# The last own tile's values projected behind the transposes of its keys

## What was changed

In the last own tile TensorE no longer projects the values between the first two query heads and the transposes. It projects them behind the transposes of that tile's keys, at the end of the stretch. ScalarE and VectorE copy and split them last, too. The last tile's transposed keys go to banks 6 and 7, which served its key projection, and no longer to 4 and 5, which the values use. The sums of squares of heads 0, 1 and 2 stand behind the transposes of the keys before, behind head 2 and behind head 3. The first group waits for the values' copies before the next group's queries write bank 5.

```diff
-        KEY_BANKS = (..., (KV0, KV1), (GATE, UP))
+        KEY_BANKS = (..., (KV0, KV1), (KV0, KV1))
...
# ScalarE
                 if t == TT - 1:
                     for h in range(2):
                         query_out(0, h, Q0_BANK[h])
-                values_hi(z, own_values(0, t), (GATE, UP))
+                else:
+                    values_hi(z, own_values(0, t), (GATE, UP))
                 norm_keys(z, z % 2)
                 keys_hi(z - 1, key_tile(0, z - 1), KEY_BANKS[t + 1])
             for h in range(2, GROUP):
                 query_out(0, h, Q0_BANK[h])
             keys_hi(z, key_tile(0, z), KEY_BANKS[TT + 1])
+            values_hi(z, own_values(0, TT - 1), (GATE, UP))
...
# TensorE
                     for h in range(2):
                         project_queries(h, Q0_BANK[h])
-                    sum_squares(0, 0)
-
-                pe.wait_ge(v_hi, 2 * z)
-                pe.wait_ge(v_split, 2 * z)
-                project_values(z, own_rows(t), (GATE, UP))
-                if t == TT - 1:
-                    sum_squares(0, 1)
                     pe.wait_ge(k_copied, 2 * z + 2)
+                if t < TT - 1:
+                    pe.wait_ge(v_hi, 2 * z)
+                    pe.wait_ge(v_split, 2 * z)
+                    project_values(z, own_rows(t), (GATE, UP))
                 transpose_keys(z - 1, KEY_BANKS[t + 1], (z - 1) % 2)
+            sum_squares(0, 0)
             for h in range(2, GROUP):
 
                 queries_read(h - 1)
                 project_queries(h, Q0_BANK[h])
-            sum_squares(0, 2)
-
-            pe.wait_ge(v_hi, 2 * z + 2)
-            pe.wait_ge(v_split, 2 * z + 2)
+                sum_squares(0, h - 1)
+
+            pe.wait_ge(k_hi, 2 * z)
+            pe.wait_ge(k_split, 2 * z)
             transpose_keys(z, KEY_BANKS[TT + 1], z % 2)
+            pe.wait_ge(v_hi, 2 * z)
+            pe.wait_ge(v_split, 2 * z)
+            project_values(z, own_rows(TT - 1), (GATE, UP))
             for done in (k_hi, k_split):
                 pe.wait_ge(done, 2 * (CT + TT))
...
                     if first and n == 1:
+
+                        pe.wait_ge(v_hi, 2 * (CT + TT))
+                        pe.wait_ge(v_split, 2 * (CT + TT))
                         next_queries(1, 0, range(2))
                         next_queries(1, 0, (2,))
...
# VectorE
                 if t == TT - 1:
                     for h in range(2):
                         query_lo(0, h, Q0_BANK[h])
-                values_lo(z, own_values(0, t), own_values(1, t), (GATE, UP))
+                else:
+                    values_lo(z, own_values(0, t), own_values(1, t), (GATE, UP))
                 keys_lo(z - 1, key_tile(0, z - 1), key_tile(1, z - 1), KEY_BANKS[t + 1])
             run(query_rms(0, 0))
             for h in range(2, GROUP):
                 query_lo(0, h, Q0_BANK[h])
             keys_lo(z, key_tile(0, z), key_tile(1, z), KEY_BANKS[TT + 1])
+            values_lo(z, own_values(0, TT - 1), own_values(1, TT - 1), (GATE, UP))
```

More of the change, by code:

```diff
@@ L215, in bass_xattn_ffn_two_layers @@
         SUMSQ = psum[:, KEYS:KEYS + GROUP * TT]
-        KEY_BANKS = ((bank[0], bank[1]), (bank[2], bank[3]), (bank[0], bank[1]), (bank[2], bank[3]), (KV0, KV1), (GATE, UP))
+        KEY_BANKS = ((bank[0], bank[1]), (bank[2], bank[3]), (bank[0], bank[1]), (bank[2], bank[3]), (KV0, KV1), (KV0, KV1))
         VALUE_BANKS = ((bank[2], bank[3]), (KV0, KV1), (GATE, UP), (KV0, KV1), (bank[0], bank[1]), (bank[2], bank[3]), (KV0, KV1), (KV0, KV1))
```

## The computation

```python
x = x + _L0_xattn_ref(_layernorm(x), ctx_4096, ...)      # quantised x1 @ x2
x = x + _L0_ffn_ref(_layernorm(x), ...)                  # NF4 weights, silu(g) * u
x = x + _L1_xattn_ref(_layernorm(x), ctx_4096, ...)
x = x + _L1_ffn_ref(_layernorm(x), ...)                  # 16 experts, top 2, and a shared one

def _L1_xattn_ref(latents, context, Wq, Wk, Wv, Wo, q_norm_w, k_norm_w):
    kv = jnp.concatenate([context, latents], axis=1)
    q = (latents @ Wq).reshape(bsz, q_len, HEADS, HEAD_DIM).transpose(0, 2, 1, 3)
    k = (kv @ Wk).reshape(bsz, kv_len, KV_HEADS, HEAD_DIM).transpose(0, 2, 1, 3)
    v = (kv @ Wv).reshape(bsz, kv_len, KV_HEADS, HEAD_DIM).transpose(0, 2, 1, 3)
    q = rms_norm(q, q_norm_w)
    k = rms_norm(k, k_norm_w)
    scores = jnp.einsum('bhgqd,bhkd->bhgqk', qg, k) * scale
    probs = jax.nn.softmax(scores)
    out = jnp.einsum('bhgqk,bhkd->bhgqd', probs, v)
    return out @ Wo
```

## Where the time went without the edit

| | before |
|---|---|
| median of 3 runs (lowest to highest) | 977.19 us (975.2 to 981.34) |
| profiled execution, its own time | 980.71 us |
| its span in the profile | 978.6 us |
| TensorE matmuls busy | 898.5 us (92%) |
| VectorE busy | 764.0 us (78%) |
| ScalarE busy | 636.3 us (65%) |
| GpSimd busy | 220.3 us (23%) |
| mean granted TensorE clock | 0.982 |

### Profiler output for the unedited kernel

One profiled execution on the slowest core, in us unless ns is written; L12 is line 12 of the kernel. 1 busy time (PEld: TensorE's weight loads), 2 busy tenths in 40 slices (PEclk: granted clock), 3 DMA queues, 4 the chain that ended last, 5 costly groups with the idle time before them and its releaser, 6 DMA issues.

```text
span 978.6 us, 14227 instructions
## 1 busy us (share of the span) xinstructions
PE 898.5 (92%) x4247; PEld 425.5 (43%) x4248; DVE 764.0 (78%) x1366; ACT 636.3 (65%) x936; POOL 220.3 (23%) x147
## 2 busy tenths in 40 slices
PE   2998999999999968899999999999998978999998
PEld 1443444444445423454444445454544434434443
DVE  7998798989675474788788887888888875777776
ACT  6764898788357567777777787777777725333331
POOL 0000000000000015444545445454545520000000
PEclk9999999999999998999999999999999998999999
DMA  8523333432201017887777767876679861222301
GB/s 329 174 79 91 103 102 92 129 97 64 76 0 65 1 24 153 168 160 134 166 143 147 167 128 158 171 156 135 123 146 181 154 193 65 97 97 96 109 20 44
DMA packets 222212, 115.86 MB, mean 118 GB/s; under 512 B 203232, under 2 KB 203232, under 8 KB 222176
## 3 DMA queue, kind: packets, MB, share of 16 engines
q1 hardware_dynamic: 222176, 115.41, 49.8%
HBM read 64.01 MB, written 1.05 MB: 66 GB/s over the span
## 4 chain that ended last, share of the span: by engine, by line
issue 59%; POOL 20%; PE 17%; DVE 2%; ACT 1%; DMA 0%; POOLq 0%; SPq 0%; DVEq 0%; ACTq 0%
POOL arena L437 20%; PE psum L750 17%; ACT arena L443 1%; DMA arena<-wo 0%; DVE arena L1433 0%; DVE arena L1524 0%; POOLq L436 0%; DVE arena L1155 0%; SPq L372 0%; ACT arena L683 0%; DVE arena L1366 0%; DVE row_max L1406 0%; DVE bn L1138 0%; DVE arena L1425 0%; DVE arena L1533 0%
## 5 line engine op out<-in xcount | busy, mean ns | idle before, releaser
L750 PE MATMUL psum<-arena 128*128 128x512 f16 x2640 | 603.7, 382 | 30.6 <-DVE arena L1360 9.5
L750 PEld LDWEIGHTS psum<-arena 128*128 128x128 f16 (+1 forms) x2640 | 255.5, 98 | 345.4 <-issue 50.7
L437 POOL TENSOR_TENSOR arena<-arena 128x768 f16<-128x768 f32 x128 | 218.7, 1709 | 568.5 <-ACT arena L443 568.5
L443 ACT ACTIVATE arena<-arena 128x768 f16<-128x768 f32 (+2 forms) x220 | 193.4, 899 | 101.4 <-DVE arena L1530 72.5
L683 ACT ACTIVATE arena<-psum,neg_max,rq_now 128x768 f32<-128x768 f32 x128 | 126.9, 991 | 86.8 <-DVE neg_max L1415 85.0
L1406 DVE TENSOR_REDUCE row_max<-psum 128x1 f32<-128x768 f32 x128 | 122.1, 954 | 54.8 <-PE psum L975 54.1
L1186 DVE SCALAR_TENSOR_TENSOR arena<-arena 128x768 f32<-128x768 f32 x168 | 148.5, 952 | 12.6 <-ACT arena L504 12.5
L974 PE MATMUL psum<-arena 128*128 (+1 forms) x384 | 134.9, 386 | 3.2 <-ACT arena L683 3.0
L504 ACT ACTIVATE arena<-arena,curve_b 128x1536 f32<-128x1536 int32 (+1 forms) x84 | 127.5, 1566 | 3.4 <-DVE arena L1186 2.7
L443 ACT ACTIVATE arena<-psum 128x512 f16<-128x512 f32 (+3 forms) x126 | 72.2, 585 | 74.7 <-PE psum L750 63.7
L975 PE MATMUL psum<-arena 128*128 (+1 forms) x384 | 106.2, 277 | 0.0
(11 more groups left out here) (125 smaller groups left out, 548.9 us busy)
## 6 DMA issues: line engine op xcount, KB each, us to landing
arena<-experts SPq DMA_DIRECT2D x20, 768.0 KB, 4.3
arena<-codes SPq DMA_DIRECT2D x14, 768.0 KB, 5.9
arena<-absmax SPq DMA_DIRECT2D x28, 384.0 KB, 5.0
arena<-wq SPq DMA_DIRECT2D x8, 1024.0 KB, 6.2
arena<-wo SPq DMA_DIRECT2D x16, 512.0 KB, 4.6
arena<-ctx_t SPq DMA_DIRECT2D x2, 1024.0 KB, 10.7
arena<-wv SPq DMA_DIRECT2D x2, 1024.0 KB, 12.7
arena<-ctx SPq DMA_DIRECT2D x2, 1024.0 KB, 15.0
```

The lines of the kernel that those rows point to most:

```text
L437: pool.tensor_tensor(lo, probs[n % 2], hi, ALU.subtract).then_inc(probs_split, 1)
L443: nc.scalar.activation(o, i, ACT.Copy, scale=scale).then_inc(done, 1)
L750: m = nc.tensor.matmul(o, lhs(a, k), rhs(b, k), start=first and n == 0, stop=last and n == total - 1)
```

## On the chip

Faster: a run takes 0.5% less time than it did.

The kernel with the change takes 971.82 us (median of 20 runs, 968.57 to 975.95), the one before 976.98 us (median of 20 runs, 971.84 to 981.34): a ratio of 0.995, 95% interval 0.9935 to 0.9965, or 3.4 to 6.4 us. The profiled execution took 974.92 us, its span is 972.8 us; like the profiled one before (980.71 us) it lies over 3 us above the median of its kernel. The engines do the same work: the matmuls' busy time falls from 898.5 to 895.2 us at a mean granted clock of 0.983 against 0.982, and what falls besides is the idle time of a few lines of attention.

The account below looks back on a forecast made before the run. TensorE was taken to set the time in some 20 us before the first scores. Less idle time, 1.7 us, plus at most 1.7 us of clock, less 1, gave about 2 us: 975.3 us, range 972.5 to 978.5.

Parts of the forecast that it names:

- the first mechanism: On TensorE ahead of the first scores, the moved values and transposes cover waits; net about 1.7 us earlier scores.
- The two covered waits: On TensorE, the value projection covers the 2.93 us wait before the scores, the transposes of the keys before the 0.96 us.
- The new wait in the query chain: At the squares of the third head, TensorE idles about 3.7 us in place of 1.67, no longer covered by the values.
- The clock: The fall of the clock under the first scores, costing 1.7 us, disappears or moves into the values; gain at most 1.7 us.
- ScalarE's weight split and table load come later and give part back: Ahead of attention on ScalarE, both come about 0.8 us later than before; 1 us taken off the gain.
- The strongest way to a slower time: New wait drops the clock under the values, ending near 353 us; their copy delays the first softmax about 2 us: 979 us.

## Looking back

### Why the prediction was wrong

The prediction was 975.3 us, 2 us faster, in a range of 972.5 to 978.5 us; measured were 971.82 against 976.98 us, 5.2 us faster. The direction and the first mechanism were right, the size was not. The sum was 1.7 us of less idle time, at most 1.7 us of clock, less 1 us for ScalarE's delay. The main cause of the gain is that the chain of the first softmax steps runs earlier: in the profiled runs the second row maximum of attention comes 3.32 us earlier, made of 1.15 us of earlier scores, 0.71 us of full clock under the first of them, and 1.46 us by which a small step of VectorE no longer waits for GpSimd. (In each step of attention VectorE takes the row maximum of the scores, ScalarE makes the exponential, and GpSimd then subtracts the exponential's high part; in the first step VectorE also splits weights of the next queries and takes small steps of a reciprocal root. Leads are counted from the sum of the last keys' squares, which stands ahead of the change.)

- **The two covered waits: right.** The waits of 0.96 us and of 2.93 us ahead of the scores are gone from the profile, since the transposes and the value projection stand in them.
- **The new wait in the query chain: mis-sized.** It was put at 3.7 us (the sum then took 3.8) and measured 2.90 us. ScalarE normalised the last keys at 335.56 us in place of 340.37 us, 4.8 us earlier and not 4.4, and all behind it came sooner. Idle time thus fell by 2.7 us, from 5.56 to 2.90 us, and not by 1.7.
- **The clock: right that it falls earlier, mis-sized.** Behind the new wait the granted clock read 0.85 and then 0.72, and the transposes and values took 1.95 and 5.98 us in place of 1.07 and 5.34 us, 1.5 us more in all. That leaves a start of the scores 1.15 us earlier. With ScalarE's copies of the values put behind its weight split, and nothing else of the change altered, the clock stayed at 1.00 in the same place, and the scores began 2.64 us earlier: TensorE does the same there, so the fall doesn't come of its order alone. Of the 1.7 us that the half clock costs over both scores, only the first score's part is on the path: filling the old 2.93 us wait with matmuls whose result is never read gave 0.78 us at the first and 0.79 us at the second row maximum. The Trainium skill, "TensorE: Matmul & The Clock Gate", Part 1, gives the clock two levels, 1.2 and 2.4 GHz. The trace agrees: a pair of score matmuls, 512 and 256 columns, began every 0.64 us under the scores of before and every 0.32 us after.
- **"ScalarE's weight split and table load come later and give part back", 1 us: the step that failed.** It has the wrong sign, and the collision of VectorE with GpSimd, on which the delay acts, had no term at all. The table load did come later, by 1.2 us and not 0.8: the first exponential waited for it until 354.76 us, though its negated row maximum had been ready 1.3 us earlier. That cost nothing further on: the second exponential began 1.23 us behind its row maximum, as before. But the delay put GpSimd's first subtraction, which follows the exponential, at 356.80 us, 1.1 us behind VectorE's first step of the reciprocal root, while before it had begun 0.10 us ahead of it and held it up: 1.61 us in place of 0.17. The second row maximum stands behind this step on VectorE. Putting the weight split ahead of the values' copies, which undoes only the delay, brought the 1.61 us back, and the second row maximum came 5.81 us behind the first, as before (5.83), and not 4.37. It took 973.65 against 976.99 us (ratio 0.9980, 0.9954 to 1.0007), where the change has 0.9950 (0.9935 to 0.9965); the intervals overlap, so in time the sign is likely and not shown. Putting the root's steps behind the second row maximum in the kernel before, with nothing else changed, took 974.74 against 976.99 us (0.9960, 0.9938 to 0.9983). This shows in time that the chain between the first two row maxima counts; 1.4 us of the 2.3 us by which it got shorter were the wait for GpSimd.
- **The strongest way to a slower time**, a fall of the clock under the values that then end near 353 us and delay the first softmax by 2 us: the fall and the delay happened, but the values ended at 350.9 us, the exponential was delayed by 1.2 us, and this was worth a gain.
- **Luck in the sum.** At the first row maximum the lead is 1.86 us, close to the 2 us of the forecast. But it is made of 2.7 us of less idle time, less 1.5 us for the clock under transposes and values, plus 0.7 us for the clock under the first score: three misses that cancel.

Behind the second row maximum the profiled runs grow apart by 2.0 us more in the first of the eight groups. Up to 1.8 us of that may not be the edit's: the kernel before with three of the root's steps moved ahead of VectorE's weight split had its first 8 row maxima within 0.2 us of before, yet led by 1.83 us at the 14th, when its clock read 0.99 in a stretch where the trace of before has 0.61. The 3.3 us of the second row maximum lie just under the measured 3.4 to 6.4 us. An estimate for a run without the fall under the values, 2.64 + 0.71 + 1.46 = 4.8 us, a sum over two kernels, lies within them. How often the clock falls under the values, and whether the change makes the later falls shorter, stays open, and with it how the median's 5.2 us split.

### What to carry to other kernels

A delay on one engine is not a cost until one knows what the engine behind it was about to collide with. Here ScalarE's delay of 1.2 us moved a GpSimd subtraction off a VectorE step and saved 1.46 us at the second row maximum. So price the timing of VectorE against GpSimd, too, where a chain has small VectorE steps next to long GpSimd ones. Look for an instruction that takes ten times its usual time in the profile before, and ask whether the edit shifts its neighbour. And before the late part of a lead between two traces is explained, align them at an event that the edit can't touch and look at a third trace that shares the first steps, as differing falls of the clock made some 1.8 us here.

### What the runs showed of the hardware

In these traces VectorE and GpSimd held each other up, down to the smallest steps. A VectorE step on 128x8 numbers took 1.61 us when it began 0.1 us behind a GpSimd subtraction of 1.69 us, and 0.49 us when it began 0.46 us ahead of its end, against 0.17 us where no subtraction ran; a GpSimd subtraction that began while VectorE's weight split ran took 2.18 us in place of 1.64. The Trainium skill, "SBUF — State Buffer", section "SBUF: two separate sides", calls the pair of ports that the two engines share an exclusive lock, for some of VectorE's operations and those of GpSimd, held for the whole instruction by whoever starts first. These rows agree. Not each step was held: a negated row maximum of 128x1 beside the running subtraction took 0.22 us, and row maxima read from PSUM took 0.95 us throughout.

The clock differs between runs of one program, and the time with it: on one chip 33 runs of the kernel before had mean granted clocks from 0.978 to 0.989 and times from 974.83 to 982.68 us, and from 344 to 348 us, behind the same 2.90 us wait and under the same matmuls, the clock read 0.72 in the changed kernel's profile and 1.00 in that of the kernel that differs from it only in the order of ScalarE's copies.
